# Moving the spreading loads of delta from SyncE's queue to ScalarE's

### What does this kernel compute?

```python
xp = einsum('bld,pd->blp', x, W_x)                 # delta_p (64), B (16), C (16)
delta = softplus(einsum('blr,dr->bld', delta_p, W_dt) + b_dt)
A_bar = exp(einsum('bld,dn->bldn', delta, A))      # d: 256 channels, n: 16 states
Bx = einsum('bld,bln->bldn', delta, B) * x[..., None]
h = A_bar[t] * h + Bx[t]                           # for each of the 512 steps t
y[t] = einsum('bdn,bn->bd', h, C[t])
x = layernorm(x + y + x * D)
# then: router softmax over the top 2 of 8 experts, expert FFNs, shared gated FFN,
# x = layernorm(x + moe(x))
```

### What does the change do?

ScalarE's program now holds the loads of delta from quad 3 on: quad 3's behind decay 0, quad 4's behind decay 8, and from decay 11 on one at the end of every fourth step, behind that step's decay and side steps. The load waits on that side for the same stores and uses of the tile as it did on SyncE's. SyncE keeps quad 2's delta load and all loads of delta times x. Sizes, tiles and bytes are the same.

```diff
--- before.py
+++ after.py
@@ -429,6 +429,17 @@
 
 
             return 64 * (1 + DT * m)
+
+        def spread(eng, what, k):
+
+            b, c = divmod(k, NQ)
+            p = place(what, k)[1]
+
+            rows = dd_d[b, what, c // 4, c % 4].rearrange("c q l -> c (q l)")
+            for j in range(4):
+                eng.dma_start(wide[what][p][j::4, :, :].rearrange("p q l -> p (q l)"),
+                              rows[j::4, :].unsqueeze(0).to_broadcast([NS, 2, 4 * L])
+                              ).then_inc(wide_in[what][p], 16)
 
         def alone(eng):
 
@@ -750,6 +761,21 @@
                         drain_of(se, m - 1, f"u{i + NI - 2}")
                     act_(th[:, i % 2, :], w[:, :], ACT.Tanh, scale=0.5).then_inc(th_ready, 1)
 
+            def load_delta(k):
+
+                b, c = divmod(k, NQ)
+                if b == 0 and c < 4:
+                    se.wait_ge(first_kept[0], 64)
+                else:
+                    se.wait_ge(kept[0], kept_with(b))
+                if k == RING + NSPREAD // 4 - 1:
+
+                    se.wait_ge(expanded, NSPREAD)
+                    se.wait_ge(scanned, 4)
+                elif k >= RING + NSPREAD // 4:
+                    se.wait_ge(decay_ready, 4 * (k - RING + 1))
+                spread(se, 0, k)
+
             def take_y(b, dt):
                 se.wait_ge(y_quads, NQ * b + 4 * dt + 4)
                 act_(rT[:, dt, :], yp[:, :], ACT.Copy).then_inc(y_taken, 1)
@@ -792,6 +818,13 @@
                         take_y(b, 0)
                     for m, name in side_steps((SCALAR_0, SCALAR_AT), b, n):
                         (prep if name in PREP_STEPS else post)(m, name)
+                    if b + n == 0:
+                        load_delta(RING)
+                    k = (NG * b + n + 1) // 4 + RING - 1
+                    if NG * b + n == NSPREAD:
+                        load_delta(RING + NSPREAD // 4 - 1)
+                    elif NG * b + n > NSPREAD and n % 4 == 3 and k < NQ * NB:
+                        load_delta(k)
                     if b == 0 and n in SHARED_ACT:
                         side, k = divmod(SHARED_ACT[n], DT)
                         se.wait_ge(shared_in, 16)
@@ -1322,19 +1355,7 @@
                     sp.wait_ge(kept[what], kept_with(b))
                 if what == 1 and k >= RING:
                     sp.wait_ge(scanned, 4 * (k - RING + 1))
-                if what == 0 and k >= RING + NSPREAD // 4:
-                    sp.wait_ge(decay_ready, 4 * (k - RING + 1))
-                elif what == 0 and k == RING + NSPREAD // 4 - 1:
-
-                    sp.wait_ge(expanded, NSPREAD)
-                    sp.wait_ge(scanned, 4)
-                p = place(what, k)[1]
-
-                rows = dd_d[b, what, c // 4, c % 4].rearrange("c q l -> c (q l)")
-                for j in range(4):
-                    sp.dma_start(wide[what][p][j::4, :, :].rearrange("p q l -> p (q l)"),
-                                 rows[j::4, :].unsqueeze(0).to_broadcast([NS, 2, 4 * L])
-                                 ).then_inc(wide_in[what][p], 16)
+                spread(sp, what, k)
 
             def rows_of(table, m):
                 return table[m * L:(m + 1) * L, :].rearrange("(t p) d -> p t d", p=P)
@@ -1377,7 +1398,6 @@
 
             for k in range(RING, NQ * NB):
                 b, c = divmod(k, NQ)
-                load_wide(k, 0)
                 load_wide(k, 1)
                 if k == 4:
                     sp.dma_start(wg_raw[:, :, :, :], A["wgu"]).then_inc(shared_in, 16)
```

### What does the profiler show before the change?

How to read it: one execution, slowest core, us unless ns; L and a number is a source line. 1 busy time by engine, 2 the same in 40 slices (tenths; PEclk the granted TensorE clock), 3 DMA queues, 4 the chain that set the end, 5 groups by cost and what they waited for, 6 DMA issues and landing times.

```text
span 621.8 us, 8067 instructions
## 1 busy us (share of the span) xinstructions
PE 472.9 (76%) x1950; PEld 318.7 (51%) x1950; DVE 421.3 (68%) x571; ACT 236.7 (38%) x402; POOL 295.7 (48%) x258
## 2 busy tenths in 40 slices
PE   4881333666988969779597999889999999999600
PEld 1320000234535645356454778678888888888500
DVE  0698584899999999999989488644344444444235
ACT  3547422851449414445144343422223222222104
POOL 0265764983796837975368140023333333333315
PEclk9565566696998968989689999999999999999855
DMA  2599989999999997998963953577777777767393
GB/s 87 140 294 333 328 267 256 253 253 307 251 286 260 267 244 205 269 267 237 324 188 119 405 172 99 189 171 169 156 176 171 162 170 165 173 157 157 64 278 135
DMA packets 73932, 133.71 MB, mean 215 GB/s; under 512 B 14480, under 2 KB 54544, under 8 KB 64784
## 3 DMA queue, kind: packets, MB, share of 16 engines
q1 hardware_dynamic: 66736, 123.85, 69.8%
q0 software_dynamic: 7152, 9.34, 8.2%
HBM read 105.47 MB, written 31.24 MB: 220 GB/s over the span
## 4 chain that ended last, share of the span: by engine, by line
PE 34%; DMA 5%; POOL 5%; issue 3%; DVE 3%; ACT 1%; POOLq 0%; DVEq 0%; SPq 0%; ACTq 0%
PE bank L637 15%; PE bank L656 10%; PE bank L556 4%; PE bank L567 3%; POOL hc L1260 2%; DMA abp<-act_quarters 2%; DMA act_quarters<-ab 2%; PE bank L620 1%; POOL slots L1245 1%; DMA fin<-acc_rows 1%; DMA acc_rows<-ob,lst 1%; POOL fin_rs L1197 1%; DVE aT L1148 1%; PE bank L504 0%; DVE wide_dx L892 0%
## 5 line engine op out<-in xcount | busy, mean ns | idle before, releaser
L1260 POOL TENSOR_TENSOR hc<-h,cc 128x512 f32<-128x512 f32 x128 | 161.2, 1276 | 117.4 <-DVE h L909 84.6
L909 DVE TENSOR_TENSOR_SCAN h<-bank,wide_dx 128x512 f32<-128x512 f32 x128 | 151.1, 1211 | 6.4 <-ACT bank L786 2.8
L637 PE MATMUL bank<-w,xbT 128*128 x468 | 117.6, 400 | 1.6 <-DVE ab L1138 0.9
L786 ACT ACTIVATE bank<-wide_delta,aneg 128x512 f32<-128x512 f32 x120 | 80.1, 688 | 64.8 <-DVE h L909 52.6
L637 PEld LDWEIGHTS bank<-w,xbT 128*128 128x128 f32 x468 | 85.2, 188 | 18.9 <-issue 2.3
L892 DVE TENSOR_TENSOR wide_dx<-wide_dx,bank 128x2048 f32<-128x2048 f32 x31 | 70.6, 2277 | 21.9 <-DMA wide_dx<-delta_rows 21.7
L1148 DVE STREAM_TRANSPOSE aT<-abp 128x512 f32<-128x512 f32 x38 | 41.8, 1101 | 57.6 <-DMA abp<-act_quarters 54.6
L656 PE MATMUL bank<-w,aT 128*128 x312 | 75.7, 387 | 4.6 <-DVE aT L1148 4.4
L1283 POOL DMA_INDIRECT acc_rows<-ob,lst x20 | 31.2, 1560 | 94.8 <-ACT ob L854 91.0
L656 PEld LDWEIGHTS bank<-w,aT 128*128 128x128 f32 x312 | 59.9, 193 | 15.8 <-issue 6.4
L556 PE MATMUL bank<-xhi,wg_hi 128*128 128x512 f32 x128 | 49.0, 467 | 24.6 <-DVE act L991 18.0
(11 more groups left out here) (146 smaller groups left out, 526.3 us busy)
## 6 DMA issues: line engine op xcount, KB each, us to landing
wide_dx<-delta_rows SPq DMA_DIRECT2D x124, 256.0 KB, 6.2
wide_delta<-delta_rows SPq DMA_DIRECT2D x120, 256.0 KB, 5.8
act_quarters<-ab SPq DMA_DIRECT2D x38, 256.0 KB, 2.8
abp<-act_quarters SPq DMA_DIRECT2D x38, 256.0 KB, 2.9
w<-in_w SPq DMA_DIRECT2D x6, 1024.0 KB, 9.4
xb<-slots SPq DMA_DIRECT2D x39, 128.0 KB, 2.2
w_raw<-in_w SPq DMA_DIRECT2D x8, 512.0 KB, 6.2
odd_rows<-in_empty SPq DMA_DIRECT2D x1, 2176.0 KB, 19.3
```

The source lines that it names most:

```text
L637: mm = nc.tensor.matmul(dst[i % 2][:, :], xbT[:, i % 2, x, k, :], w1_flat[:, ds(base + ((w * DT + k) * 2 + half) * INTER, INTER)], start=( ...
L786: act_(decay, delta, ACT.Exp, scale=aneg[:, n:n + 1]).then_inc(decay_ready, 1)
L909: nc.vector.tensor_tensor_scan(out=h[:, n % 4, :], data0=da[(NG * b + n) % 3][:, :], data1=wide[1][(NG * b + n) // 4 % RING][:, n % 4, :], ...
L1260: po.tensor_tensor(out=hc[:, n % 8, :], in0=h[:, n % 4, :], in1=cc[:, b % 2, :], op=ALU.mult).then_inc(hc_ready, 1)
```

### How fast was the old version?

| | |
|---|---|
| time, median of 3 runs | 629.49 us (625.3 to 629.91) |
| the profiled execution: its time, its span | 623.61 us, 621.8 us |
| mean granted TensorE clock | 0.857 |
| TensorE busy | 472.9 us (76%) |
| VectorE busy | 421.3 us (68%) |
| GpSimd busy | 295.7 us (48%) |
| ScalarE busy | 236.7 us (38%) |
| VectorE waiting for delta times x, 60 to 400 us | 18.8 us in 5 waits, the longest 8.8 us |
| ScalarE waiting for VectorE's scans before decays, 100 to 332 us | 34.3 us in 17 waits |
| ScalarE waiting for TensorE's gate products, 100 to 332 us | 68.3 us in 23 waits |

### What did the forecast say?

The prediction took VectorE's products and scans to set the pace, hardly waiting for transfers from about 110 us on. It summed 629.5 - 5 + 4 = 628.5 us, range 617 to 641.

### Did it help?

Slower: a run takes 1.4% more time than it did.

With the loads of delta on ScalarE's queue the kernel took 636.21 us (634.82 to 637.54, 4 runs) beside 629.70 us (625.30 to 630.06, 4 runs) for the kernel before on the same chip. The medians differ by 6.5 us; the ratio on record is 1.0136, with a 95% interval of 1.0097 to 1.0175: slower by somewhat over 1%.

A forecast was written before the change was run, and what follows sets the result against it.

The forecast's parts named there:

- the front gain: At quad 8's delta-times-x load: SyncE issues it up to 5 us earlier, recovering 5 us of VectorE's 8.84 us wait.
- The loss beside the gates: In quads ending beside a gate, four ScalarE issues delay the next decay; VectorE loses 4 us in all.
- The rival that it named: ScalarE's issues delay tanhs, so VectorE waits in some twenty quads: 650 us at worst, 640 with half; over 1% slower 0.29.
- -5 + 4: Whole kernel, in us: 5 recovered at quad 8's late load, 4 lost by VectorE beside the gates, from 629.5.

### Why was the prediction wrong?

The slower time has two causes of about the same size, and the first is the one that the prediction had wrong. The main cause: the delta loads, on a queue of their own, took a share of DMA engines that were already full, from transfers that were needed sooner. Between 43 and 112 us packets of ScalarE's queue took 36.3% of the engines' time and those of SyncE's 65.5%, at 294 GB/s in total as before (293). The weights of the shared expert's gates landed after 21.3 us instead of 14.9, the first load of x after 17.3 us instead of 11.3. (A quad is four channel groups of the scan; VectorE multiplies the quad's delta-times-x tile by B in one product, then scans it with decays that ScalarE computes from delta. Quad 9's product stood at 110.21 us before.) With only quads 3 to 8 moved the kernel took 631.17 us beside 627.56, ratio 1.0069 (1.0035 to 1.0103), and in its trace quad 9's product was 4.2 us late. With the same issues and waits on ScalarE but only 20 bytes a partition each, the large loads left with SyncE, the ratio was 1.0003 (0.9954 to 1.0051) and quad 9's product 2.2 us early. The second cause is that ScalarE is held by the issues in the later quads, so that decays come late: with such small loads at quads 9 to 31 alone the kernel took 632.73 us beside 629.44, ratio 1.0095 (1.0054 to 1.0135). By the medians the two parts are 3.6 and 3.3 us, beside 6.5 for the whole change.

- **The step that failed: the front gain.** It said that SyncE, rid of two delta issues of 2.5 us, would issue quad 8's late delta-times-x load up to 5 us earlier, that this load would no longer share its transfer with a delta load ahead of it, and that 5 us of VectorE's 8.84 us wait would be recovered. The load was issued 6.7 us later instead (98.56, before 91.91 us), and the product of quad 9 came 6.0 us later, not 5 us earlier. I had counted the queue's issue time and not the bytes: SyncE's time there was not 5 us of issues but the wait for the first load of x, and that one now landed behind a delta load that SyncE's order used to keep back. Moving the real loads from quad 9 on lengthened SyncE's stand at x from 11.95 to 16.13 us and made quad 8's product 7.1 us late; the same issues with small loads left 12.04 us and 0.9 us.
- **The same, earlier.** The prediction counted the front at quad 8 only. The product of quad 5 was already 7.7 us late: its load took until about 75.6 us, some 23 us after its last issue (16 before), and ahead of it a decay stood behind a ScalarE step that waited 2.7 us for the gate weights. Issue time does not explain that, since with small loads in the places of quads 3 to 8 quad 5's product was only 0.9 us late.
- **The loss beside the gates was right in mechanism and about right in size.** The prediction gave 1.0 us to the step where the issues stand between a gate's tanh and the next decay, and 0.85 us was measured there. It counted 4 us in all. VectorE's waits for decays behind 125 us rose from 1.0 to 6.1 us, 1.8 of it in two waits at steps where ScalarE loads its function tables and not at a gate; the timed runs with small loads at quads 9 to 31 say 3.3 us by the medians and 6 by the ratio.
- **The rival that it named did not appear.** Later tanhs, and TensorE's and VectorE's steps waiting behind them, were to cost 2 us in each of some twenty quads. ScalarE's wait for gate products fell from 68.3 to 56.1 us behind 125 us, and VectorE's wait for them stayed (3.6 and 3.4 us).
- **A hold that looked bad and was free.** Quad 8's load waits on ScalarE for stored rows; with the issues ScalarE stood 8.8 us there in the run with small loads at quads 3 to 8. VectorE lost 2.68 us there and waited 2.74 us less at the next load. The run that gave this load back to SyncE and moved quads 3 to 7 alone was no faster (1.0077).

The range, 617 to 641 us, held the time, but partly by luck: its upper end is near the 640 us of the delayed tanhs, which did not come. The sum did not hold: -5 + 4 was forecast, and the 5 had the wrong sign. The two parts, timed apart, have ratios of 0.69% and 0.95% over 1, together 1.6%, inside the interval of the whole change (0.97 to 1.75%). Whether the real bytes of quads 9 to 31 cost anything behind quad 9 stays open. With those real loads moved the kernel was 1.24% slower (0.3 to 2.2%), but its trace had lost 5.8 us by quad 9, and behind quad 9 VectorE waited for no transfer there.

The Trainium skill, "DMA: Bandwidth & Descriptors", section "Issuing engines are not separate DMA queues", says that DMAs of all issuing engines run on the same 16 DMA engines and interleave, and that a second issuing engine saves only the sequencer's time to initiate them. The traces agree: the two queues together moved what one had moved, 294 and 293 GB/s. The Trainium skill, "DMA: Bandwidth & Descriptors", section "Queues, rings and completion order", says that each DMA engine goes round its queues packet by packet. By that rule a load on a second queue overtakes what waits in the first, which is what the late gate weights and the late load of x are; I had not drawn that conclusion. The shares of 36.3 and 65.5% show that both queues were served in the same stretch, but no run here shows the unit.

### What carries over to other kernels?

One queue is also an order: it keeps loads that are needed late behind loads that are needed soon. Here, with the DMA engines full, a second queue gave its loads a share at once (36.3%) and took it from what the first queue still had to bring. So where a profile shows full DMA engines, before moving a load ask which transfers in flight it will now overtake and who waits for those. A load issued from an engine that computes costs that engine its issue time in order (here 2.45 us for four), and this was free only where the work behind it had slack. To tell the two costs apart, issue small loads at the same places and leave the bytes where they were.

### What did the runs show of the hardware?

- The same kernel varied by up to 11 us from run to run (622.05 to 633.27 us in 19 runs of the kernel before), and the stretch from quad 9 to quad 31, in traces of kernels that are alike there, took 217.0 to 222.2 us. A single pair of traces prices a change of 1% badly here; the waits by releaser were steadier than the times of single quads.
- An issue of 256 KB and one of 20 or 64 bytes a partition (32 partitions in each case) held ScalarE equally long, about 2.45 us for four. The issue's cost did not follow the bytes.
- Loads of 640 bytes on ScalarE's queue took 6.5 us to land (median, 43 to 112 us) while SyncE's queue kept the engines full, against 10.8 us for the 256 KB of delta times x: on a queue of its own a load of a four-hundredth of the bytes still took over half as long.
